# Last LayerNorm of a small transformer: normalise on ScalarE, multiply and add 256 wide on VectorE

**Profile.** How to read it: one execution, slowest core, us unless ns; L and a number is a source line. 1 busy time by engine, 2 the same in 40 slices (tenths; PEclk the granted TensorE clock), 3 DMA queues, 4 the chain that set the end, 5 groups by cost and what they waited for, 6 DMA issues and landing times. The chain is left out here.

```text
span 302.5 us, 6182 instructions
## 1 busy us (share of the span) xinstructions
PE 268.0 (89%) x1814; PEld 242.0 (80%) x1814; DVE 245.3 (81%) x755; ACT 150.7 (50%) x419; POOL 167.4 (55%) x240
## 2 busy tenths in 40 slices
PE   5999999969999995278899999998999899999981
PEld 4899999957787873166789998887999899888881
DVE  1898888966578686458899998887779679999995
ACT  2165455652656446367689997643001544444410
POOL 0532236022857746653655553338879577777752
PEclk9999999997999999559999999999979999999997
DMA  7993000000000000000000000000000001111111
GB/s 209 388 437 155 2 1 0 3 0 2 0 0 1 2 2 0 0 0 2 1 0 4 0 4 0 3 1 2 0 2 0 2 0 35 38 35 37 36 55 52
DMA packets 6559, 11.44 MB, mean 38 GB/s; under 512 B 504, under 2 KB 5240, under 8 KB 6144
## 3 DMA queue, kind: packets, MB, share of 16 engines
q1 hardware_dynamic: 6528, 11.06, 10.1%
HBM read 8.96 MB, written 2.10 MB: 37 GB/s over the span
## 5 line engine op out<-in xcount | busy, mean ns | idle before, releaser
L1199 POOL TENSOR_SCALAR onehot<-z_all,res 128x256 fp32r<-128x256 int32 x16 | 14.8, 926 | 33.0 <-PE bank L465 25.8
L717 PE MATMUL bank<-w2m,z_all 128*128 128x128 f32 x256 | 31.2, 275 | 0.6 <-DVE z_all L1154 0.6
L717 PEld LDWEIGHTS bank<-w2m,z_all 128*128 128x128 f32 x256 | 29.9, 192 | 0.8 <-issue 0.8
L1238 POOL TENSOR_TENSOR hid_lo<-hid_act,hid_hi 128x512 fp32r<-128x512 f32 x16 | 20.7, 1296 | 17.4 <-ACT hid_hi L772 16.8
L848 ACT ACTIVATE z_all<-bank,b1m 128x256 f32<-128x256 f32 x32 | 13.4, 470 | 31.9 <-PE bank L707 31.9
L705 PE MATMUL bank<-w_hi,x_hi 128*128 128x256 f32 x64 | 19.5, 305 | 3.8 <-POOL x_lo L1300 3.0
L1300 POOL TENSOR_TENSOR x_lo<-w1m,x_hi 128x512 fp32r<-128x512 f32 x16 | 20.9, 1307 | 0.0
L984 DVE TENSOR_SCALAR hid_hi<-bank,nbvec 128x512 fp32r<-128x512 f32 x16 | 12.0, 747 | 10.2 <-PE bank L545 9.4
L746 ACT ACTIVATE probT<-bank 128x512 f32<-128x512 f32 x16 | 9.6, 597 | 19.5 <-PE bank L483 19.5
L738 ACT ACTIVATE prob<-bank,nmax 128x256 f32<-128x256 f32 x32 | 14.8, 471 | 7.4 <-DVE nmax L908 7.3
L642 PE MATMUL bank<-gdiag,tv 128*128 128x128 f32 x128 | 17.4, 294 | 1.2 <-DVE gdiag L1103 1.2
(11 more groups left out here) (229 smaller groups left out, 954.9 us busy)
## 6 DMA issues: line engine op xcount, KB each, us to landing
tv<-in_tv_W SPq DMA_DIRECT2D x2, 2048.0 KB, 18.0
out<-prob SPq DMA_DIRECT2D x16, 128.0 KB, 1.8
z_all<-in_x SPq DMA_DIRECT2D x1, 1024.0 KB, 9.2
later_in<-in_later SPq DMA_DIRECT2D x1, 647.0 KB
z_all<-in_x SPq DMA_DIRECT2D x2, 256.0 KB, 5.6
z_all<-in_x SPq DMA_DIRECT2D x1, 512.0 KB, 7.1
res<-in_ffn SPq DMA_DIRECT2D x1, 512.0 KB, 10.1
res<-in_tables SPq DMA_DIRECT2D x1, 261.5 KB, 2.9
```

The costliest lines, as they stand in the source:

```text
L717: mm = pe.matmul(o_b[u][:, k * P:(k + 1) * P], hid2[:, u, f, k * P:(k + 1) * P], w2m[:, b, f, :], start=(f == 0), stop=(f == FCH - 1))
L1238: pool.tensor_tensor(hid_lo[:, f, :], hid_act[:, k, :], hid_hi[:, f, :].bitcast(F32), ALU.subtract).then_inc(lo_pool, 1)
```

**Old kernel.**

| | before |
|---|---|
| time, median of 3 runs (lowest to highest) | 306.24 us (305.46 to 306.29) |
| the profiled execution: its time, and its span | 304.25 us, 302.5 us |
| busy over the span: PE, DVE, ACT, POOL | 89%, 81%, 50%, 55% |
| granted TensorE clock, mean | 0.96 of full speed |

**Task.**

```python
h = jax.nn.relu(jnp.einsum('bsd,bfd->bsf', x, W1m) + b1m[:, None, :])
out = jnp.einsum('bsf,bdf->bsd', h, W2m) + b2m[:, None, :]
res = x + out
mu = res.mean(axis=-1, keepdims=True)
var = res.var(axis=-1, keepdims=True)
return (res - mu) * jax.lax.rsqrt(var + LN_EPS) * lng + lnb
...
h = h + _L0_ffn_ref(_layernorm(h, axis=-1), ...)
```

**Patch.** ScalarE gets a third stage, `norm_d`: for each half it computes r * rs - mean * rs as one activation with a scale and a bias per token. VectorE computes the bias (`shift_d`), multiplies by the gain (`scale_d`) and adds `res2` (`finish`), the last two over 256 columns at once. `center` is gone. The stages of VectorE have new lags and a new order.

```diff
@@ -319,6 +319,7 @@
         res_ready, bn3_ready, aggr3_ready, var3_ready, rstd3_ready, scaled_ready, o_ready = (
             sem(n) for n in ("res_ready", "bn3_ready", "aggr3_ready", "var3_ready", "rstd3_ready",
                              "scaled_ready", "o_ready"))
+        shift3_ready, norm3_ready = (sem(n) for n in ("shift3_ready", "norm3_ready"))
         stored = [sem("stored_even"), sem("stored_odd")]
 
         pe_code, peT, ident, avg, diag, merge_c = (
@@ -356,6 +357,9 @@
                     in_tail(i)
 
         BEFORE_BIASES = 4
+
+        def halves(t):
+            return t.rearrange("p (k d) -> p k d", k=2)
 
         def merge_bank(c):
             return c % 2 if c < 8 else c % 4
@@ -848,8 +852,16 @@
                     act.activation(hid2[:, u, f, :], bank[2 * u][:, f * T:(f + 1) * T], ACT.Relu,
                                    bias=b1m[:, f, bass.ds(b, 1)]).then_inc(relu2_act, 1)
 
+            def norm_d(b, u):
+                after(act, shift3_ready, b + 1)
+                after(act, o_ready, b - 1)
+                for k in range(2):
+                    ins = act.activation(ln_s[:, u, k * P:(k + 1) * P], r_s[:, u, k * P:(k + 1) * P],
+                                         ACT.Identity, bias=nm1[:, u, k:k + 1], scale=rs1[:, u, k:k + 1])
+                ins.then_inc(norm3_ready, 1)
+
             act.wait_ge(merged_dve, 16)
-            pipeline(act, [(round_d, 0), (relu_d, 1)], NB, unroll=4)
+            pipeline(act, [(round_d, 0), (relu_d, 1), (norm_d, 3)], NB)
 
 
         @block.vector
@@ -1159,6 +1171,7 @@
                     dve.wait_ge(mb_ready, NB)
                     dve.wait_ge(hlb_ready, NB)
                 after(dve, out_ready, b + 1)
+                after(dve, norm3_ready, b - 1)
                 dve.tensor_tensor(r_s[:, u, :], bank[6 + u][:, 0:T], x13[:, b, :], add).then_inc(res_ready, 1)
 
             def stats_d(b, u):
@@ -1166,26 +1179,26 @@
                 row_stats([r_s[:, u, 0:P], r_s[:, u, P:T]], bn1, u, bn3_ready)
 
             def aggregate_d(b, u):
+                after(dve, shift3_ready, b - 1)
                 row_aggregate(bn1, mv1, u, b, bn3_ready, aggr3_ready)
 
-            def center(b, u):
-                after(dve, aggr3_ready, b + 1)
-                for k in range(2):
-                    ins = dve.scalar_tensor_tensor(ln_s[:, u, k * P:(k + 1) * P], r_s[:, u, k * P:(k + 1) * P],
-                                                   mv1[:, u, k, 0:1], lng[:, 0, :], sub, mult)
-                ins.then_inc(scaled_ready, 1)
+            def shift_d(b, u):
+                after(dve, rstd3_ready, b + 1)
+                after(dve, norm3_ready, b - 1)
+                dve.scalar_tensor_tensor(nm1[:, u, :], mv1[:, u, :, 0], -1.0, rs1[:, u, :],
+                                         mult, mult).then_inc(shift3_ready, 1)
+
+            def scale_d(b, u):
+                after(dve, norm3_ready, b + 1)
+                dve.tensor_tensor(halves(ln_s[:, u, :]), halves(ln_s[:, u, :]),
+                                  lng[:, 0, :].unsqueeze(1).to_broadcast([P, 2, D]), mult).then_inc(scaled_ready, 1)
 
             def finish(b, u):
                 after(dve, scaled_ready, b + 1)
-                after(dve, rstd3_ready, b + 1)
                 after(dve, stored[u], 8 * (b - u))
-                for k in range(2):
-                    ins = dve.scalar_tensor_tensor(o_s[:, u, k * P:(k + 1) * P], ln_s[:, u, k * P:(k + 1) * P],
-                                                   rs1[:, u, k:k + 1], res2[:, b, k * P:(k + 1) * P],
-                                                   mult, add)
-                ins.then_inc(o_ready, 1)
-
-            pipeline(dve, [(relu_d, 0), (residual_d, 1), (center, 2), (stats_d, 1), (finish, 2), (aggregate_d, 1)], NB, unroll=4)
+                dve.tensor_tensor(o_s[:, u, :], ln_s[:, u, :], res2[:, b, :], add).then_inc(o_ready, 1)
+
+            pipeline(dve, [(relu_d, 0), (scale_d, 3), (shift_d, 2), (residual_d, 1), (finish, 3), (stats_d, 1), (aggregate_d, 1)], NB)
 
 
         @block.gpsimd
@@ -1304,7 +1317,7 @@
                 held_until(pool, aggr3_ready, b + 1)
                 pool.tensor_scalar(ve1[:, u, :], mv1[:, u, :, 1], LN_EPS, None, ALU.add).then_inc(var3_ready, 1)
                 after(pool, var3_ready, b + 1)
-                after(pool, o_ready, b - 1)
+                after(pool, norm3_ready, b - 1)
                 pool.tensor_tensor(rs1[:, u, :], ve1[:, u, :], nhalf[:, 0:2], ALU.pow).then_inc(rstd3_ready, 1)
 
             pipeline(pool, [(split_d, 0), (rstd_d, 3)], NB, unroll=4)
```

**Effect.** Change in run time: +3.5%.

The changed kernel takes 316.18 us (median of 4 runs, 314.79 to 317.63) against 305.85 us before (median of 4): the ratio is 1.0346, 95% interval 1.0273 to 1.0418, so it is slower by about 10 us. In the profiled execution (317.53 us, span 315.7 us) the last stage happens to begin 2.34 us later than in the one of before (GpSimd's first `w_lo` at 234.84 against 232.50 us), with a lower granted clock ahead of it (0.91 against 0.93 from 100 to 200 us) in stages that the change doesn't touch; the stage itself, from that `w_lo` to the end of the span, grew from 70.0 to 80.9 us.

The account below looks back on a forecast made before the run. The prediction took a ring of waits through GpSimd, VectorE and ScalarE to bound the last stage: some 4.5 us a turn against 3.78, 0.7 us more in each of twelve turns, 8.6 us, giving 314.8 us, within 311 to 318.5 us.

Parts of the forecast that it names:

- The ring closes and sets the turn: Last stage: GpSimd's split waits, through ScalarE's rounding and norm and VectorE's shift, for its own rstd; some 4.5 us a turn.
- the two activations: ScalarE's normalisation in each turn: two activations of 128 columns, priced at about 0.6 us by the times for 256 columns.
- the subtractions: GpSimd's part of each turn from `w_lo` to the end of `x_lo`, put at 2.08 us.
- the handovers: Four passes from engine to engine in each turn of the last stage, estimated at about 0.3 us together.
- Twelve longer turns cost 8.6 us: Last stage: each of twelve turns grows by 0.7 us over 3.78 us, 8.6 us in all.
- The end comes out even: End of the last stage: VectorE's backlog goes, but each batch's chain from rstd to store grows; counted as even.
- The change lightens VectorE enough for TensorE to set the turn, were it not for the ring: Last stage: by VectorE alone, the batch would shorten from 3.78 us until TensorE bounds it at 3.44 us.
- The strongest way to the other side: Last stage: rstd comes early enough for ScalarE's round; twelve batches at 0.34 us less, about 302 us; chance of faster 0.09.
- TensorE's floor: Last stage: the shortest batch TensorE allows, 3.44 us, taken from its busy 9.10 of 10 us and 3.78 us a batch.

**Why the prediction was right.**

The main cause of the slowdown is the order of work on ScalarE. The kernel before rounded its operands on ScalarE a batch ahead of GpSimd's subtractions. In the changed kernel the normalisation of batch b stands ahead of the rounding of batch b+4, and it needs a scale that GpSimd computes only after the subtractions of batch b+3. So GpSimd waits, through VectorE and ScalarE, for its own result, a ring of waits: it stood still 1.50 us in each turn (the work from one batch to the next), and a turn took 4.60 us where it had taken 3.78 us. With the normalisation moved behind the next rounding, which opens the ring and leaves the work the same, the kernel took 308.41 us where the changed one took 316.18 us and the kernel before 305.90 us beside it. With the normalising activations done twice in their place, the turn grew to 5.47 us, though ScalarE was idle for 2.28 us of it.

Point by point:

- **The ring closes and sets the turn.** It held. The prediction summed it to about 4.5 us (its terms add up to 4.57); it measured 4.60. Within it GpSimd's `ve` and `rs` (the variance plus eps, and its inverse root) took 1.19 us, not 0.97, the two activations 0.78 to the next start, not 0.6; the subtractions took 1.92, not 2.08, and the handovers about 0.15, not 0.3, a guess that rested on no row. The sum came out this close partly by luck, as these misses nearly cancel. The activations were priced as if half the columns took less time; one of 128 columns was recorded at 0.49 us, the relu's of 256 columns at 0.46 us.
- **Twelve longer turns cost 8.6 us.** They cost 9.7 us (45.85 us before, 55.58 us after), 0.81 us each and not 0.7.
- **The end comes out even**, VectorE's backlog against a longer chain from rstd to store. It did not: from the start of the last batch's subtractions to the end of the kernel the changed one took 1.1 us longer, 15.9 against 14.7 us.
- **The change lightens VectorE enough for TensorE to set the turn, were it not for the ring.** This step failed. With GpSimd out of the way, at the end of the stage, a turn of VectorE's list took 2.68 us before and 2.78 us with the normalisation moved behind the rounding. The two wide operations and the shift saved about 0.1 us against the four narrow ones once the shift's wait for `rs` is counted (0.93 against 1.04 us from start to next start), but the aggregation now stands directly behind the statistics and waits for them, 0.57 us against 0.40 us. And beside GpSimd's subtractions VectorE lost 1.1 us a turn before (3.78 against 2.68 us) and 1.3 us with the ring open (4.10 against 2.78 us), so it set the turn again, at 4.10 us. With GpSimd's 128x512 subtraction left out besides, VectorE's add fell from 1.24 to 0.41 us and the turn to 3.22 us.
- **The strongest way to the other side: ScalarE's rounding is not held up, and TensorE's 3.44 us a turn gives about 302 us.** That was out of reach for the reason above: opening the ring gave 308.41 us. TensorE's floor was also too high: with GpSimd's larger subtraction left out as well, TensorE was busy without a break at 3.22 us a turn.

The Trainium skill, on the page "Perfetto Trace Analysis", section "Optimizing Scalar/DVE Operations", holds that larger operations can improve the throughput of a saturated engine, and that handing some work of a saturated VectorE to ScalarE may make sense. Here VectorE was saturated and both were done; its busy time from 255 to 285 us fell from 30.00 to 23.13 us, and the turn grew by 0.82 us. Throughput of one engine was the smaller half of the question; the order in which the other engines come to their work was the larger, as 7.8 of the 10.3 us came back with the order alone.

**What to carry to other kernels.**

Before moving a step to an idle engine, write down for each engine the order of its stages with their lags, and follow every wait from the new step backwards: if the chain comes back to the same engine within one batch, its length is a floor for the turn, whatever the busy shares say. Put the new step behind whatever the next batch needs from that engine. Price an engine's list with the lengths that its operations have beside their neighbours, not alone: here a two-column operation took 0.16, 0.67 or 1.21 us, depending on what GpSimd was doing.

**What the runs showed of the hardware.**

VectorE operations with two inputs in SBUF that started while a GpSimd subtraction ran were held until it ended: the 256-column add took 1.24 us beside it and 0.41 us without, the two-column shift 0.67 or 1.21 us and 0.16 us. The residual, with one of its two inputs in PSUM, kept its 0.41 us beside the same subtractions, and the relu (0.84 us for two) and, in the kernel before, the row statistics (0.47 us) were not lengthened either. Beside GpSimd's `rs`, 0.71 us on two columns, the 256-column multiply kept its 0.41 us too (with the normalisation moved behind the rounding). It goes the other way as well: GpSimd's 128x256 subtraction took 1.01 instead of 0.73 us where VectorE's multiply started within 0.02 us of it (in the kernel with the normalisation done twice). The Trainium skill, on the page "SBUF — State Buffer", section "Who interferes with whom", states this as a rule: a VectorE instruction with two SBUF inputs contends with a GpSimd instruction that reads SBUF, while one with at most one SBUF input, outside its two-port modes, does not. These traces agree for the subtractions, by the numbers above (1.24 against 0.41 us for the add, 0.41 us for the residual either way).

In the changed kernel TensorE's clock stayed at 1.00 of its higher level, 2.4 GHz, from 255 to 285 us, with TensorE busy 22.49 of 30 us and waiting up to 1.1 us at a time; with the normalisation done twice it was busy 23.26 of the same 30 us, waited up to 2.0 us at a time, and the granted clock was 0.89 on average. That lengthened no turn there: one at a granted clock of 1.00 took 5.47 us and the next, at 0.76, 5.48 us. TensorE was not on the ring.
